# Routing in groups of chunks inside the middle stage, with a table of expert slots in device memory

### What does this kernel compute?

```python
x = layernorm(x + mamba(x))                 # x: (2, 2048, 256)
probs = softmax(x @ Wr)                     # Wr: (256, 8)
e     = argmax(probs); p_max = max(probs)   # one expert for each token
h     = gelu(x @ W1[e] + b1[e])             # W1: (8, 256, 1024)
x     = layernorm(x + p_max * (h @ W2[e] + b2[e]))
```

### Which lines change?

Routing no longer waits for the last chunk. The chunks are routed in groups of four (the last four as three and one). After a group's last chunk is normalised, VectorE picks the experts of its tokens, TensorE counts their ranks with a running total of the groups before, and VectorE forms for each token the row expert x 4096 + rank of a table in device memory (slots). GpSimd scatters the pair (token, probability) of each token to that row, 128 tokens in one indirect transfer. The table is filled with vacant entries before. The first eight blocks are fixed, one for each expert, and are read from the table by one plain transfer; the other 31 are listed by a short calculation in the course of block 0, and each reads its 128 entries by an indirect transfer ahead of the gather of its rows. The mean's part in the logits is taken out of the router's weights at the start. The second part of the layer norm moves from VectorE to ScalarE, the ring of residual rows has four places where it had two, b1 and b2 load early, and each late expert has its own semaphore. GpSimd no longer waits for the last scatters.

```diff
+RING = 4
+CAP = T
+SLOTS = NE * CAP
+GROUPS = [(lo, 4) for lo in range(0, NC - 4, 4)] + [(NC - 4, 3), (NC - 1, 1)]
+GMAX = 4
+PICK, PLACE = 6, 5
+def sorted_in(t):
+
+    steps = {lo + j: min(lo + n + 6 + j, max(lo + n + 5, NC + 3)) for lo, n in GROUPS for j in range(n)}
+    return [c for c in range(NC) if steps[c] == t]
+
+
+def due(t, after):
+
+    return [g for g, (lo, n) in enumerate(GROUPS) if lo + n + after == t]
@@ SyncE @@
+            sp.dma_start(slots.rearrange("(p s) x -> p (s x)", p=P), vacant).then_inc(s_vacant, 16)
...
+                c = t - 3
+                if on(c):
+
+                    wait(sp, s_x1st[c % RING], 16 * (c // RING))
+                    sp.dma_start(u_res[:, c % RING, :], u[c % NB, (c // NB) * P:(c // NB + 1) * P, :]
+                                 ).then_inc(s_ures[c % RING], 16)
...
+            sp.wait_ge(s_slots, 16 * NC)
+            sp.dma_start(entries[:, 0:STATIC, :], slots.rearrange("(e s) x -> s e x", e=NE)[0:P, :, :]).then_inc(g_static, 16)
@@ GpSimd @@
+                    wait(pool, q_rstd, 3 * c + 2)
+                    pool.tensor_scalar(shift[:, c:c + 1], mv[:, c, 0:1], rstd[:, c:c + 1], -1.0, ALU.mult, ALU.mult
+                                       ).then_inc(q_rstd, 1)
+                for c in sorted_in(t):
+
+                    if c == 0:
+                        pool.wait_ge(s_vacant, 16)
+                    wait(pool, r_place, PLACE * (group_of(c) + 1))
+                    pool.indirect_dma_start(slots, bass.IndirectOffsetOnAxis(ap=slot_i[:, c:c + 1], axis=0),
+                                            pairs[:, c, :], None, bounds_check=SLOTS - 1, oob_is_err=False
+                                            ).then_inc(s_slots, 16)
...
+                c = i + AHEAD + 1
+                if STATIC <= c < BLOCKS:
+
+                    wait(pool, s_route, 1)
+                    pool.indirect_dma_start(entries[:, c, :], None, slots,
+                                            bass.IndirectOffsetOnAxis(ap=idx_i[:, c - STATIC:c - STATIC + 1], axis=0),
+                                            bounds_check=SLOTS - 1, oob_is_err=False).then_inc(g_entry[c % 2], 16)
...
+                    if c >= STATIC:
+                        wait(pool, g_entry[c % 2], 16 * ((c - STATIC) // 2 + 1))
...
-            for q in range(4):
-                pool.wait_ge(g_out[q], 16 * len(range(q, BLOCKS, 4)))
@@ TensorE @@
+                    n = GROUPS[g][1]
+
+                    wait(pe, q_r, 4 * min(t - 5, NC - 1) + 2)
+                    wait(pe, r_pick, picks(g + 1))
+                    ranks = bank[3][:, 0:n * NE]
+                    pe.matmul(ranks, masks[:, M_LT, :], flat(onehot[:, 0:n, :]), start=True, stop=False)
+                    pe.matmul(ranks, ones, flat(before[g % 2][:, 0:n, :]), start=False, stop=True).then_inc(r_rank, 1)
...
-            pe.wait_ge(s_rv, ROUTE_ONEHOT)
-            pe.matmul(bank[0][:, 0:NC * NE], masks[:, M_LT, :], flat(onehot), start=True, stop=True)
-            pe.matmul(bank[1][:, 0:NC * NE], ones, flat(onehot), start=True, stop=True).then_inc(s_rp, 1)
-
-            for g in range(NC // GT):
-                pe.wait_ge(s_ohs, 2 * g + 2)
-                pe.wait_ge(s_ohb, 2 * (g + 1))
-                for c in range(GT * g, GT * g + GT):
-                    mm = pe.matmul(bank[2][:, 0:values * COLS], oh_slot[g % 2][:, c % GT, :], oh_blk[:, :, c, :],
-                                   start=(c == 0), stop=(c == NC - 1))
-                mm.then_inc(s_inv, 1)
-
-            pe.wait_ge(s_route, 2)
-            pe.wait_ge(s_early, EARLY)
-            pe.wait_ge(s_late, LATE)
+            mamba_done(pe)
+            pe.matmul(bank[5][:, 0:NE], ones, before[len(GROUPS) % 2][:, 0, :], start=True, stop=True).then_inc(s_count, 1)
...
+                    expert_ready(pe, c)
+                    if c >= STATIC:
+                        wait(pe, s_route, 1)
+                        e = pe.value_load(eb_i[0:1, c - STATIC:c - STATIC + 1], min_val=0, max_val=NE - 1)
+                    expert[c] = bass.ds(e, 1) if c >= STATIC else slice(c, c + 1)
@@ ScalarE @@
+                if t == NC + 3:
+
+
+                    act.wait_ge(s_ures[(NC - 1) % RING], 16 * NC // RING)
                     act.wait_ge(q_inz, NC)
-                    expert_dma(act, s_late, 5, (1,))
-                if t == NC + 3:
-
-
+                    expert_dma(act, s_late[5], 5, (1,))
                     act.wait_ge(q_yv, 4 * NC)
...
+                for g in due(t, 5):
+                    n = GROUPS[g][1]
+
+                    wait(act, r_pick, picks(g) + 3)
+                    wait(act, r_place, PLACE * g)
+                    act.activation(ex[:, 0:n, :], lt[:, 0:n, :], ACT.Exp).then_inc(r_exp, 1)
+                c = t - 5
+                if on(c):
+
+                    wait(act, q_rstd, 3 * c + 3)
+                    act.activation(u_res[:, c % RING, :], u_res[:, c % RING, :], ACT.Identity, bias=shift[:, c:c + 1],
+                                   scale=rstd[:, c:c + 1]).then_inc(q_x1, 1)
@@ VectorE @@
-                if on(r):
-
-                    wait(dve, q_rstd, 2 * r + 2)
-                    dve.tensor_scalar(u_res[p], u_res[p], mv[:, r, 0:1], rstd[:, r:r + 1], ALU.subtract,
-                                      ALU.mult).then_inc(q_x1, 1)
+                for g in due(t, 5):
+                    lo, n = GROUPS[g]
+
+                    wait(dve, r_exp, g + 1)
+                    dve.tensor_reduce(total[:, 0:n], ex[:, 0:n, :], AX, ALU.add).then_inc(r_place, 1)
+                    wait(dve, r_place, PLACE * g + 1)
+                    dve.tensor_reduce(slot_f[:, 0:n], placed[:, 0:n, :], AX, ALU.add).then_inc(r_place, 1)
+                    wait(dve, r_place, PLACE * g + 2)
+                    dve.reciprocal(pairs[:, lo:lo + n, 1], total[:, 0:n]).then_inc(r_place, 1)
+                    wait(dve, r_place, PLACE * g + 3)
+                    dve.tensor_copy(slot_i[:, lo:lo + n], slot_f[:, 0:n]).then_inc(r_place, 1)
+                for g in due(t, 4):
+                    lo, n = GROUPS[g]
+                    cs = slice(lo, lo + n)
+                    over = lambda v: v.unsqueeze(2).broadcast_to([P, n, NE])
+
+                    wait(dve, q_rstd, 3 * (lo + n))
+                    wait(dve, r_place, PLACE * g)
+                    dve.tensor_tensor(lt[:, 0:n, :], logits[:, cs, :], over(rstd[:, cs]), ALU.mult).then_inc(r_pick, 1)
+                    wait(dve, r_pick, picks(g) + 1)
+                    dve.tensor_reduce(top[:, 0:n], lt[:, 0:n, :], AX, ALU.max).then_inc(r_pick, 1)
+                    wait(dve, r_pick, picks(g) + 2)
+                    dve.tensor_tensor(lt[:, 0:n, :], lt[:, 0:n, :], over(top[:, 0:n]), ALU.subtract).then_inc(r_pick, 1)
+
+                    wait(dve, r_pick, picks(g) + 3)
+                    dve.scalar_tensor_tensor(out=first[:, 0:n, :], in0=lt[:, 0:n, :], scalar=0.0,
+                                             in1=prio.unsqueeze(1).broadcast_to([P, n, NE]), op0=ALU.is_equal,
+                                             op1=ALU.mult).then_inc(r_pick, 1)
+                    wait(dve, r_pick, picks(g) + 4)
+                    dve.tensor_reduce(low[:, 0:n], first[:, 0:n, :], AX, ALU.max).then_inc(r_pick, 1)
+                    wait(dve, r_pick, picks(g) + 5)
+                    wait(dve, r_rank, g)
+                    dve.tensor_tensor(onehot[:, 0:n, :], first[:, 0:n, :], over(low[:, 0:n]), ALU.is_equal).then_inc(r_pick, 1)
+                    for j in range(n):
+                        q, nxt = (g % 2, j + 1) if j + 1 < n else (1 - g % 2, 0)
+                        wait(dve, r_pick, picks(g) + PICK + j)
+                        dve.tensor_tensor(before[q][:, nxt, :], before[g % 2][:, j, :], onehot[:, j, :], ALU.add
+                                          ).then_inc(r_pick, 1)
 
             mamba_steps(step)
...
-            for g in range(NC // GT):
-                cs = slice(g * GT, g * GT + GT)
-                dve.tensor_tensor(blk_eq[:, cs, :], iota_blk.unsqueeze(1).broadcast_to([P, GT, COLS]),
-                                  blk[:, cs].unsqueeze(2).broadcast_to([P, GT, COLS]), ALU.is_equal).then_inc(s_ohe, 1)
-                wait(dve, s_inv, g - 1)
-                dve.tensor_tensor(oh_slot[g % 2], iota_slot.unsqueeze(1).broadcast_to([P, GT, P]),
-                                  slot[:, cs].unsqueeze(2).broadcast_to([P, GT, P]), ALU.is_equal).then_inc(s_ohs, 1)
-
-                dve.wait_ge(s_ohe, g + 1)
-                dve.tensor_tensor(oh_blk[:, 2, cs, :], blk_eq[:, cs, :],
-                                  prob_lo[:, cs].unsqueeze(2).broadcast_to([P, GT, COLS]), ALU.mult).then_inc(s_ohs, 1)
...
+            def block_table():
+                blocks_i, blocks, start, first_row, cnt = (tiny[:, k, :] for k in range(5))
+                epad = NE // 2
+                over_j = lambda v: v.unsqueeze(1).broadcast_to([P, COLS, NE])
```

(156 more changed lines are left out.)

218 lines of the change are left out of this document (72 added, 146 removed).

### What did one profiled run look like?

How to read it: one execution, slowest core, us unless ns; L and a number is a source line. 1 busy time by engine, 2 the same in 40 slices (tenths; PEclk the granted TensorE clock), 3 DMA queues, 4 the chain that set the end, 5 groups by cost and what they waited for, 6 DMA issues and landing times. The chain is left out here.

```text
span 790.2 us, 15102 instructions
## 1 busy us (share of the span) xinstructions
PE 710.9 (90%) x5124; PEld 585.3 (74%) x5124; DVE 531.4 (67%) x1428; ACT 416.9 (53%) x957; POOL 429.3 (54%) x471
## 2 busy tenths in 40 slices
PE   5977999999999999999999414999999999999993
PEld 4865677777777776776775313999999999999992
DVE  1276999999999999999998487244444444434441
ACT  1238777777877887877875100333334333333330
POOL 0014687787787787787676217254444445444422
PEclk9989999999999999999999855999999999999997
DMA  8209300001000400020000810111110111011100
GB/s 274 67 1 319 108 15 28 21 21 29 25 17 28 129 21 28 27 68 29 28 17 25 292 68 22 33 35 33 38 41 28 38 41 40 29 41 36 30 6 0
DMA packets 30668, 42.97 MB, mean 54 GB/s; under 512 B 4637, under 2 KB 25761, under 8 KB 30466
## 3 DMA queue, kind: packets, MB, share of 16 engines
q1 hardware_dynamic: 16354, 15.92, 6.3%
q10 hardware_dynamic: 10496, 16.78, 6.2%
q0 software_dynamic: 3744, 9.31, 3.9%
HBM read 33.61 MB, written 9.31 MB: 54 GB/s over the span
## 5 line engine op out<-in xcount | busy, mean ns | idle before, releaser
L939 DVE SCALAR_TENSOR_TENSOR arena<-bank,arena 128x128 f32<-128x128 f32 x576 | 154.2, 341 | 7.5 <-ACT arena L749 7.3
L419 POOL TENSOR_TENSOR one_pass<-arena 128x1024 fp32r<-128x1024 f32 x64 | 120.1, 1898 | 53.6 <-ACT arena L763 53.6
L700 PE MATMUL bank<-arena 128*128 128x128 f32 x1248 | 146.9, 276 | 0.3 <-issue 0.3
L700 PEld LDWEIGHTS bank<-arena 128*128 128x128 f32 x1248 | 143.6, 193 | 0.7 <-issue 0.6
L712 PE MATMUL bank<-arena 128*128 x624 | 141.0, 379 | 0.0
L865 ACT ACTIVATE arena<-bank,arena 128x128 f32<-128x128 f32 x312 | 89.2, 369 | 83.8 <-PE bank L700 83.8
L712 PEld LDWEIGHTS bank<-arena 128*128 128x128 f32 x624 | 115.6, 190 | 14.1
L525 PEld LDWEIGHTS bank<-arena 128*128 128x128 f32 x768 | 94.5, 196 | 17.9 <-issue 14.5
L525 PE MATMUL bank<-arena 128*128 128x131 f32 x768 | 95.4, 281 | 2.9 <-DVE arena L939 2.8
L1141 DVE TENSOR_TENSOR arena<-bank,arena 128x256 f32<-128x256 f32 x39 | 16.6, 425 | 117.2 <-PE bank L712 117.2
L480 POOL TENSOR_SCALAR arena<-arena 128x1 f32<-128x1 f32 x39 | 8.9, 229 | 137.2 <-DVE arena L1150 137.2
(11 more groups left out here) (170 smaller groups left out, 1202.8 us busy)
## 6 DMA issues: line engine op xcount, KB each, us to landing
arena<-in_L_ffn_W ACTq DMA_DIRECT2D x16, 1024.0 KB, 7.6
arena<-in_L_attn_u SPq DMA_DIRECT2D x16, 256.0 KB, 6.0
arena<-in_L_attn_u SPq DMA_DIRECT2D x32, 128.0 KB, 2.1
x_rows<-arena SPq DMA_DIRECT2D x32, 128.0 KB, 1.7
arena<-in_L_attn_in_proj_w SPq DMA_DIRECT2D x1, 1280.0 KB, 9.7
arena<-in_L_ffn_b SPq DMA_DIRECT2D x1, 1024.0 KB, 4.8
arena<-x_rows,arena POOLq DMA_INDIRECT x39, 3.4
out<-arena POOLq DMA_INDIRECT x39, 2.5
```

Source lines behind the costliest of these rows:

```text
L419: pool.tensor_tensor(ub[part], heads(values_, c, P), masks[:, M_LE, :].unsqueeze(1) .broadcast_to([P, NH, P]), ALU.mult).then_inc(q_ub, 1)
L700: mm = pe.matmul(bank[(1, 6)[p] + m // 4][:, (m % 4) * P:(m % 4 + 1) * P], w1_cur[p][:, k, m * P:(m + 1) * P], xgT[p][:, k, :], start=(k = ...
L939: dve.scalar_tensor_tensor(out=cv[p][:, m, :], in0=conv_in(m, k, P), scalar=cw_sb[:, m, k:k + 1], in1=cv[p][:, m, :], op0=ALU.mult, op1=AL ...
```

### How fast was the old version?

| | before |
|---|---|
| median of 3 executions | 793.25 us (791.91 to 795.39) |
| profiled execution, its own time | 791.95 us |
| span of the profiled execution | 790.2 us |
| TensorE busy | 710.9 us (90%) |
| VectorE busy | 531.4 us (67%) |
| GpSimd busy | 429.3 us (54%) |
| ScalarE busy | 416.9 us (53%) |

### What did the forecast say?

The prediction took a serial stretch, nearly all VectorE's routing, before the first expert product as the bound; 793.25 us less 29 us for its earlier start plus 3 us for products waiting on picks gave 767 us, range 755 to 781 us.

### Did it help?

The edit cost 2.2% of the run time.

The changed kernel takes 810.23 us (median of 4 runs, 807.89 to 811.82). The kernel before, on the same chip, takes 793.54 us (4 runs). The ratio is 1.0217, with a 95% interval of 1.0195 to 1.0239. The prediction was 767 us, in a range of 755 to 781 us.

What follows compares the result with a forecast made beforehand.

Steps and rivals of the forecast that it cites:

- The expert stage should keep its pace: Expert stage, after the first expert product: claimed to run as fast as before, with no time added.
- the first expert product waits for serial routing: Between the last residual load (446.40 us) and the first expert product (493.34 us): nearly everything is VectorE's routing in small operations.
- Products that wait on picks would cost the middle stage 3 us in all: Middle stage: 3 us added in all for products waiting on the picks.
- VectorE's added operations and the normalisation it loses are nearly even: Middle stage, VectorE: each group adds about fifteen small operations, some 3 us, and loses four normalisations of 0.42 us and waits.
- The strongest way to be slower: Picks and ranks stall each of 32 steps by over 1 us: 35 us against 29 gained, 799 us; chance of slower 0.04.
- the gain of 29 us: Behind the last chunk: the first expert product should start near 464 us, 29 us earlier.
- The last rows would be normalised near 445 us: End of the last chunks: with a ring of four the 5.91 us load is off the path, last rows normalised near 445 us.
- The last scatter would cost 1.05 us to issue and 2.5 us to land: Behind the last chunk's routing: the last scatter takes 1.05 us of GpSimd and 2.5 us to land.
- Four us for the places, four for the read of the entries, five for the gather: Behind the last chunk: small operations, rank product and exponential about 4 us, static entries' read 4 us, first gather 5 us.
- the other terms: Before the first expert product: among them transposes and a margin for busy queues, 3 us.

### Why was the prediction wrong?

The main cause of the loss is where the rank products stand in TensorE's order. These two small products of each group count the ranks, and they need the picks, VectorE's choice of each token's expert. They come right behind the channel products of a step, while VectorE does the picks at the end of the step before, so TensorE stands still: 28.7 us in nine groups, 17.0 us of it in six stops of the middle stage. In one of them it stood for 3.00 us, and behind that stop it ran 3.70 us at a granted clock of 0.57. With these two products moved to the end of TensorE's step, VectorE's product on them moved along and no work taken away, the kernel took 792.61 us instead of 810.23 us, as much as before the change. In the middle stage VectorE had not waited for the ranks, so the gain there is TensorE's.

That explains why the kernel became slower, but not the whole error: 792.61 us is still 25.6 us above the forecast of 767 us. The rest lies in the terms for the last chunks and the last scatter below.

Of VectorE's and GpSimd's queues the Trainium skill ("PSUM — Partial Sum Buffer", section "Engine vs sequencer instructions") says that they are strictly first in, first out, and of matmuls that they start and complete in program order. The trace agrees for the matmuls: the segment sums, products of the mixer that need no pick, began only at 254.59 us, behind the rank products that had waited until 254.15 us.

Point by point (a normalised chunk is stored once per step, so the time between two stores is a step; the drain is the stretch behind the 29th of the 32 stores):

- **"The expert stage should keep its pace", and the first expert product waits for serial routing.** Right. The blocks keep 7.25 us each; the gathers and scatters cost what they did. The stage grew by 2.3 us at its two ends.
- **Products that wait on picks would cost the middle stage 3 us in all, and VectorE's added operations and the normalisation it loses are nearly even.** This is the step that failed first, and the one behind the measured loss. With the rest of the change but without the routing of the first 28 chunks, the stretch of 28 chunks took 319.0 us instead of 327.3 us; with the routing it took 347.0 us, 28.0 us more. About half, 13.7 us, is TensorE's stop for the picks and its lower clock behind it: it went when the rank products were moved. The other 14.3 us stayed, in one long step of each group, where the picks' 2.05 us stand as one block before VectorE's next taps. VectorE is 96% busy in that stretch and has 11.1 us more work in it than without the early routing; that this work makes the 14.3 us was not shown by a run of its own. The balance on VectorE came out near even by luck: the waiting that left with the normalisation was 12.8 us, where the one row read for it (0.16 us) gives 4.5 us, and an addition that the change left as it was took 12.5 us longer (31.4 against 18.9 us). And a balance of busy time can't show a wait in another engine's order.
- **The strongest way to be slower: picks and ranks stall TensorE and VectorE in each of 32 steps, 35 us, 799 us.** The mechanism was named rightly and given too small a chance. It was not each of the 32 steps but two steps of each group, and its price was of the size forecast: 28.0 us in the middle stage against the 35 us named. The kernel came out 11 us above 799 us because the gain of 29 us set against it, an earlier first expert product, did not come.
- **The last rows would be normalised near 445 us.** The load of residual rows did leave the path, but the drain holds picks as well. From the 29th store to the last normalisation the forecast needed 8.7 us (445 less 436.3); it took 20.6 us. With the routing of the first 28 chunks left out it took 12.0 us (429.17 to 441.15 us), so 8.6 us were the routing of those chunks, whose last group falls into the drain, with the longest single wait of TensorE for the picks, 6.1 us, in it.
- **The last scatter would cost 1.05 us to issue and 2.5 us to land.** Mis-sized: from the last row numbers (480.32 us) to the landing (499.43 us) it took 19.1 us. 4.5 us of it GpSimd spent on issuing earlier scatters, and 14.64 us went from the last issue to the landing. The 2.5 us were read from another transfer, the scatter of 128 rows of 1 KB in the expert stage; a scatter of 128 pairs of 8 bytes took 4.8 us in the median where it came alone, in the middle stage. Here nine came within 17 us beside 5 MB of weights. With the weight loads held back until the first block's rows were gathered, the last one landed in 9.14 us; with only the last four chunks' scatters left in, in 6.35 us; with both, in 4.51 us.
- **Four us for the places, four for the read of the entries, five for the gather.** Near: 4.4 us (475.96 to 480.32), 4.8 us (499.45 to 504.27) and 2.8 us to the first transposes (504.27 to 507.11).

Put together: 16.6 us too little for the middle stage (19.6 against 3), 11.9 us for the drain, 15.6 us for the last scatter (19.1 against 3.55) and 2.3 us for the expert stage are 46.4 us; the start and the other terms came out 2.4 us shorter together. That makes 44.0 us between the forecast and the profiled execution; by the medians it is 43.2 us.

On small transfers, the Trainium skill ("DMA: Bandwidth & Descriptors", section "Specifications") says that below 512 bytes a transfer is done as a read-modify-write and misses line rate. The runs fit that but do not isolate it: on GpSimd's queue 128 pieces of 8 bytes, alone, land in 4.8 us in the median, and 128 pieces of 1 KB, in another stage, in 2.5 us.

What stays open is why nine scatters land in 9.14 us, twice what one alone takes, even with no weight loads beside them; that they wait for one another was shown only by leaving most of them out.

### What carries over to other kernels?

Work that hides in the gaps of a pipeline must also stand at a place in each in-order engine's program where its inputs are already there: two products of 0.4 us, placed too early in the step, cost this kernel 17.6 us, which came back when they were placed at its end. When moving work into a busy stage, ask of every engine what it will hold up behind it while it waits, not only how much busy time is added. A transfer's landing time holds for its kind and for the traffic it was read in: for the one that ends the chain, count the size of its pieces, what is issued just ahead of it and what runs beside it.

### What did the runs show of the hardware that was not expected?

- A stop of TensorE of 3.00 us, at a granted clock of 1.00 until its end, was followed by 3.70 us at 0.57. The same four segment sums took 1.98 us there and 1.16 us in the step before. Over the 3.70 us behind the six stops of the middle stage, 2.71 to 3.00 us long, the granted clock was 0.57, 0.60, 0.67, 0.73 and 0.73, and 1.00 behind the shortest.
- A scatter of 128 pairs of 8 bytes landed in 3.5 to 6.6 us, 4.8 us in the median, in the middle stage, where one came per step; the last of the nine in the drain took 14.64 us.
- VectorE's addition of two tiles of 128x512 in SBUF (the third addition into the mixer's output y) ran 0.68 us in the median before and 1.19 us after, up to 1.47 us, with the same operands, and 1.22 us with the early routing left out. In the timelines it is long where GpSimd works on a product of its own at the same time (1.37 us from 249.26 us, with GpSimd's product from 249.04 to 250.08 us beside it). The Trainium skill ("GPSIMD Engine Reference", section "1. Specifications") says that GpSimd's SBUF interfaces are shared with VectorE, with contention for instructions that have two SBUF inputs; the traces agree with it but no run isolates it.
- One of the picks' additions of 128x8 values took 1.87 us where the median is 0.17 us, at the end of the middle stage (455 us); that is 1.7 us of the 6.1 us that TensorE waited there.
